# Routed expert weights split once in the shared stage and read from a ring of four places by register

### What is the reference?

```python
x = x + mixer(layernorm(x))                    # B=4, L=512, H=256
xt = layernorm(x).reshape(-1, 256)             # T = 2048 tokens
scores = sigmoid(xt @ w_router.T)              # E = 8
topk_w, topk_i = top_k(scores, 2); topk_w /= topk_w.sum(-1)
comb = zeros((T, 8)).at[arange(T)[:, None], topk_i].add(topk_w)
gate = silu(einsum('th,eih->tei', xt, wg))     # I = 640
up = einsum('th,eih->tei', xt, wu)
out = einsum('te,teh->th', comb, einsum('tei,ehi->teh', gate * up, wd))
out += einsum('tji,jhi->th', silu(einsum('th,jih->tji', xt, sg)) * einsum('th,jih->tji', xt, su), sd)
return x + out
```

### What was edited?

The eight routed experts are split once, within the shared stage: their fp32 weights come one by one into two staging places, in four parts of 960 columns; ScalarE makes the high part, and GpSimd (experts 2, 3 and 0) or VectorE (the others) the low part, between the steps of the shared stage. The split weights of experts 2 to 7 are written to DRAM (`split_d`); those of 0 and 1 stay in SBUF. In the routed stage a ring of four places in SBUF holds the split weights, expert e in place (10 - e) mod 4; SyncE loads experts 2 to 7 into it as places come free, and TensorE addresses the place through a register that it reads for each tile, and waits for the load with another. The tokens are no longer scattered into `slot_x`: the row numbers alone are, and GpSimd gathers the 128 rows of each tile from `xn2_d` by an indirect DMA, into two places in turn. The first tile's gate and up products are issued right behind the last shared down product, with its turned tokens in bank 3.

```diff
-        wres = rb("wres", [P, NE, WEXP])
-        over_split = [(1 + 4 * i, 2 + 4 * i) for i in range(NSH)]
-        early = over_split[0][-1] + 1
-        stage_at = (0, NE - 1)
-        stage = [wres[:, i, :] for i in stage_at]
-        picked = wres[:].rearrange("p e n -> p (e n)")[:, 0:TOPK * TILES * DM].rearrange("p (k t d) -> p k t d", k=TOPK, t=TILES)
+        ring = rb("ring", [P, PLACES, 2, WEXP], F32R)
+        place_of = lambda e: (10 - e) % PLACES
+        stage = [staging[:, i, :] for i in range(2)]
+        wh, wl = ([ring[:, 2 * i + 1, j, :] for i in range(NSH)] for j in range(2))
...
+        ORDER = (2, 3, 4, 5, 6, 7, 0, 1)
+        STORED = NE - 2
+        STAGE_OF = (1, 0, 0, 1, 0, 1, 0, 1)
+        LOW_BY_POOL = (0, 1, 6)
+        def part(j, i):
+            at = slice(i * PART, (i + 1) * PART)
+            home = ring[:, place_of(ORDER[j]) if j >= STORED else place_of(0)]
+            return stage[STAGE_OF[j]][:, at], home[:, 0, at], home[:, 1, at]
...
-            sp_.dma_start(stage[1], experts_d[NE + 1]).then_inc(stage_loaded[1], 16)
-            for e in range(NE):
-                if e not in stage_at and all(e not in pair_ for pair_ in over_split):
-                    sp_.dma_start(wres[:, e, :], experts_d[e]).then_inc(late_loaded if e == early else wres_loaded, 16)
+            def load_part(j):
+                if j >= 2:
+                    low, count = low_count(j - 2)
+                    sp_.wait_ge(low, count + 4)
+                sp_.dma_start(stage[STAGE_OF[j]], experts_d[ORDER[j]]).then_inc(part_loaded[STAGE_OF[j]], 16)
+            def save(j):
+                low, count = low_count(j)
+                for i in range(4):
+                    at = slice(i * PART, (i + 1) * PART)
+                    sp_.wait_ge(low, count + i + 1)
+                    sp_.dma_start(split_d[ORDER[j]][:, :, at], ring[:, place_of(0), :, at].bitcast(F32)).then_inc(part_saved[i], 16)
+            load_part(0)
...
+            sp_.dma_start(stage[0], experts_d[ORDER[1]]).then_inc(part_loaded[0], 16)
+            save(0)
+            sp_.dma_start(stage[1], experts_d[NE + 1]).then_inc(stage_loaded[1], 16)
+            save(1)
+            sp_.dma_start(stage[0], experts_d[ORDER[2]]).then_inc(part_loaded[0], 16)
             sp_.wait_ge(wl_ready, 2 * PIECES)
-            sp_.dma_start(wres[:, stage_at[1], :], experts_d[stage_at[1]]).then_inc(wres_loaded, 16)
-            sp_.wait_ge(down_step, CH * IT)
-            for e in over_split[0]:
-                sp_.dma_start(wres[:, e, :], experts_d[e]).then_inc(wres_loaded, 16)
-            sp_.wait_ge(rows_sent, 16 * TOPK * TILES)
-            sp_.dma_start(by_slot_tile, slot_row.rearrange("(s p) o -> s (p o)", p=P)).then_inc(rows_loaded, 16)
-            sp_.wait_ge(xg_sent, 16 * TOPK * TILES)
-            slot_tile = lambda d, n: d[bass.ds(n * P, P), :]
-            sp_.dma_start(xs_first, slot_tile(slot_x, 0)).then_inc(xs_loaded, 16)
-            sp_.dma_start(xs, slot_tile(slot_x, 1)).then_inc(xs_next_loaded, 16)
-            with sp_.Fori(2, SLOTS) as n:
-                sp_.wait_ge(xst_ps, n)
-                sp_.dma_start(xs, slot_tile(slot_x, n)).then_inc(xs_next_loaded, 16)
+            sp_.dma_start(stage[1], experts_d[ORDER[3]]).then_inc(part_loaded[1], 16)
+            for j in range(2, STORED):
+                save(j)
+                load_part(j + 2)
+                if j == 3:
+                    sp_.wait_ge(rows_sent, 16 * TOPK * TILES)
+                    sp_.dma_start(rows_f[:], slot_row.rearrange("(p s) o -> p (s o)", p=P)).then_inc(ring_loaded, 16)
+            def load_split(e):
+                sp_.wait_ge(ring_loaded, 16 * (e - 1))
+                sp_.dma_start(ring[:, place_of(e)].bitcast(BITS), split_d[e].bitcast(BITS)).then_inc(ring_loaded, 16)
+            for i in range(4):
+                sp_.wait_ge(part_saved[i], 16 * STORED)
+            for j in range(STORED, NE):
+                low, count = low_count(j)
+                sp_.wait_ge(low, count + 4)
+            load_split(2)
+            sp_.wait_ge(down_step, NSH * CH * IT)
+            load_split(3)
+            sp_.wait_ge(experts_ready, 3)
+            for e in range(PLACES, NE):
+                sp_.wait_ge(ry_ready, sp_.value_load(free_i[0:1, e - PLACES:e - PLACES + 1], min_val=1, max_val=SLOTS))
+                load_split(e)
...
+            def part_low(j):
+                _, count = low_count(j)
+                for i in range(4):
+                    whole, high, low = part(j, i)
+                    pool.wait_ge(part_high, 4 * j + i + 1)
+                    pool.tensor_tensor(low, whole, high.bitcast(F32), ALU.subtract).then_inc(pool_low, 1)
+            part_low(0)
+            part_low(1)
             pool.wait_ge(slots_ready, 1)
-            to_slot = lambda k, t: bass.IndirectOffsetOnAxis(ap=slot_i[:, k, t:t + 1], axis=0)
-            for b in range(TILES // SENT):
-                pool.wait_ge(xg_loaded, 16 * (b + 1))
-                for c in range(SENT):
-                    t = b * SENT + c
-                    for k in range(TOPK):
-                        pool.indirect_dma_start(slot_x, to_slot(k, t), xg[:, c, :], None).then_inc(xg_sent, 16)
             pool.wait_ge(rows_filled, 16)
-            pool.wait_ge(numbers_ready, 5)
             for t in range(TILES):
                 for k in range(TOPK):
-                    pool.indirect_dma_start(slot_row, to_slot(k, t), row_of[:, k, t:t + 1], None).then_inc(rows_sent, 16)
-            def split_low(n, i):
-                e = pool.value_load(expert_i[0:1, n:n + 1], min_val=0, max_val=NE - 1)
-                pool.wait_ge(w_high_ready[i], n + 1)
-                pool.tensor_tensor(piece(w_low, i), resident(e, i), piece(w_high, i).bitcast(F32), ALU.subtract).then_inc(w_low_ready[i], 1)
+                    pool.indirect_dma_start(slot_row, bass.IndirectOffsetOnAxis(ap=slot_i[:, k, t:t + 1], axis=0), row_of[:, k, t:t + 1], None).then_inc(rows_sent, 16)
+            def fetch(n):
+                if n >= 2:
+                    pool.wait_ge(xst_ps, n - 1)
+                pool.indirect_dma_start(xs[:, n % 2, :], None, xn2_d, bass.IndirectOffsetOnAxis(ap=slot_token[:, n:n + 1], axis=0)).then_inc(xs_loaded[n % 2], 16)
...
-            split_low(0, HALF1)
-            split_low(1, HALF1)
-            split_low(0, DOWN1)
-            pool.wait_ge(rows_ready, 1)
+            for i in range(2):
+                pool.wait_ge(xn2_saved[i], 16 * TILES // 2)
+            pool.wait_ge(rows_ready, 2)
+            fetch(0)
+            fetch(1)
+            part_low(6)
+            fetch(2)
+            fetch(3)
             for n in range(SLOTS):
-                if n + 2 < SLOTS:
-                    split_low(n + 2, HALF1)
+                if n + 4 < SLOTS:
+                    fetch(n + 4)
                 send(n)
-                if n + 1 < SLOTS:
-                    split_low(n + 1, DOWN1)
...
+            def part_high_of(j, i):
+                whole, high, low = part(j, i)
+                act.wait_ge(part_loaded[STAGE_OF[j]], 16 * sum(STAGE_OF[x] == STAGE_OF[j] for x in range(j + 1)))
+                if j < STORED or ORDER[j] == 0:
+                    if j:
+                        act.wait_ge(part_saved[i], 16 * j)
+                else:
+                    act.wait_ge(down_step, CH * IT)
+                act.activation(high, whole, ACT.Copy).then_inc(part_high, 1)
+            def shared_and_split(par, q, items, first=False):
+                parts = [(j, i) for j in items for i in range(4)]
+                for i in range(IT):
+                    hidden(par, q, i, first)
+                    if i:
+                        for j, at in parts[(i - 1) * len(items):i * len(items)]:
+                            part_high_of(j, at)
...
-            def split_high(n, i, e, loads=None):
-                if loads is not None:
-                    act.wait_ge(late_loaded, loads)
-                if i >= DOWN0:
-                    act.wait_ge(ry_ps, n)
-                elif not isinstance(n, int) or n:
-                    act.wait_ge(ru_ps, 2 * n if i == HALF1 else 2 * n - 1)
-                act.activation(piece(w_high, i), resident(e, i), ACT.Copy).then_inc(w_high_ready[i], 1)
...
+            shared_and_split(0, 3, (0, 2), one_a_step(2))
             add_shared(0, CH - 1)
-            shared(1, 0, None)
-            with dve.Fori(1, CH) as q:
-                shared(1, q, (1, q - 1))
-            def expert_of(n):
-                return dve.value_load(expert_i[0:1, bass.ds(n, 1)], min_val=0, max_val=NE - 1)
-            def tile_split_low(n, i, e):
-                dve.wait_ge(w_high_ready[i], n + 1)
-                dve.tensor_tensor(piece(w_low, i), resident(e, i), piece(w_high, i).bitcast(F32), ALU.subtract).then_inc(w_low_ready[i], 1)
+            gated(1, 0, 0)
+            for i in range(1, IT):
+                gated(1, 0, i)
+                part_low(3, i - 1)
```

(168 more changed lines are left out.)

108 lines of the change are left out of this document (24 added, 84 removed).

### Where does the old version spend its time?

How to read it: one execution, slowest core, us unless ns; L and a number is a source line. 1 busy time by engine, 2 the same in 40 slices (tenths; PEclk the granted TensorE clock), 3 DMA queues, 4 the chain that set the end, 5 groups by cost and what they waited for, 6 DMA issues and landing times.

```text
span 749.4 us, 14402 instructions
## 1 busy us (share of the span) xinstructions
PE 643.1 (86%) x4079; PEld 568.9 (76%) x4079; DVE 566.3 (76%) x909; ACT 435.7 (58%) x821; POOL 377.2 (50%) x323
## 2 busy tenths in 40 slices
PE   3959989989989789999999978898898898889830
PEld 2647768868877667888888868888888888888820
DVE  6767888897887467764344449999999999999935
ACT  3654764764673242342223248888888888888821
POOL 2024254154164200144467717777778778778734
PEclk9989999999999679999999999999999999999985
DMA  9700000000000073022282042111110111111036
GB/s 319 273 1 1 8 15 8 9 14 7 7 14 15 15 317 126 22 79 84 78 322 58 0 162 92 42 36 34 42 42 28 42 42 34 36 42 35 28 129 229
DMA packets 30676, 54.12 MB, mean 72 GB/s; under 512 B 4525, under 2 KB 26836, under 8 KB 29236
## 3 DMA queue, kind: packets, MB, share of 16 engines
q1 hardware_dynamic: 25924, 40.49, 15.4%
q0 software_dynamic: 4432, 9.33, 3.6%
q10 hardware_dynamic: 288, 3.93, 1.3%
HBM read 35.08 MB, written 18.65 MB: 72 GB/s over the span
## 4 chain that ended last, share of the span: by engine, by line
PE 55%; DVE 18%; issue 13%; ACT 5%; DVEq 5%; DMA 2%; POOL 0%; ACTq 0%; SPq 0%; POOLq 0%
PE bank L1317 14%; PE bank L1319 12%; PE bank L1318 12%; DVE x2l L1244 5%; PE bank L1435 3%; DVEq L1239 3%; DVE rhl L1254 2%; PE bank L1426 2%; PE bank L1410 1%; DVE res L1310 1%; PE bank L1418 1%; ACT xc L566 1%; DVE gate L1077 1%; DVE hl L1079 1%; DVE xsl L1248 1%
## 5 line engine op out<-in xcount | busy, mean ns | idle before, releaser
L1244 DVE TENSOR_TENSOR x2l<-wres,x2h 128x768 fp32r<-128x768 f32 x117 | 185.5, 1611 | 11.9 <-ACT x2h L765 11.2
L496 POOL TENSOR_TENSOR x2l<-wres,x2h 128x512 fp32r<-128x512 f32 (+1 forms) x78 | 153.3, 1966 | 69.6 <-ACT x2h L765 68.6
L765 ACT ACTIVATE x2h<-wres 128x768 fp32r (+2 forms) x195 | 155.6, 839 | 1.7 <-issue 1.0
L1317 PE MATMUL bank<-x2h,xsh 128*128 128x256 f32 (+1 forms) x312 | 102.9, 330 | 28.3 <-DVE xsl L1248 28.2
L1319 PE MATMUL bank<-x2h,xsl 128*128 128x256 f32 (+1 forms) x312 | 95.8, 307 | 0.0
L1318 PE MATMUL bank<-x2l,xsh 128*128 128x256 f32 (+1 forms) x312 | 95.6, 306 | 0.0
L1317 PEld LDWEIGHTS bank<-x2h,xsh 128*128 128x128 f32 x312 | 58.6, 188 | 38.0 <-issue 35.0
L484 POOL DMA_INDIRECT slot_x<-xg,slot_i x32 | 34.7, 1083 | 85.7 <-DVE slot_i L1181 47.3
L701 ACT ACTIVATE hh<-gate 128x512 fp32r<-128x512 f32 x40 | 25.3, 632 | 76.1 <-DVE gate L1077 76.1
L1317 PE MATMUL bank<-x2h,wh 128*128 (+1 forms) x160 | 63.7, 398 | 1.9 <-DVE wl L1198 1.7
L1318 PE MATMUL bank<-x2l,wh 128*128 (+1 forms) x160 | 63.4, 396 | 0.0
(11 more groups left out here) (247 smaller groups left out, 1766.1 us busy)
## 6 DMA issues: line engine op xcount, KB each, us to landing
wres<-experts_dram SPq DMA_DIRECT2D x8, 1920.0 KB, 12.7
slot_x<-zero SPq DMA_DIRECT2D x1, 4992.0 KB, 22.7
xg<-slot_x SPq DMA_DIRECT2D x38, 128.0 KB, 2.0
wres<-chosen_y SPq DMA_DIRECT2D x16, 256.0 KB, 5.4
wres<-experts_dram ACTq DMA_DIRECT2D x2, 1920.0 KB, 9.3
xn_d<-xn SPq DMA_DIRECT2D x16, 128.0 KB, 1.7
xg<-xn_d SPq DMA_DIRECT2D x8, 256.0 KB, 2.7
out_dram<-res SPq DMA_DIRECT2D x8, 256.0 KB, 4.4
```

The lines of the kernel that those rows point to most:

```text
L496: pool.tensor_tensor(piece(w_low, i), resident(e, i), piece(w_high, i).bitcast(F32), ALU.subtract).then_inc(w_low_ready[i], 1)
L765: act.activation(piece(w_high, i), resident(e, i), ACT.Copy).then_inc(w_high_ready[i], 1)
L1244: dve.tensor_tensor(piece(w_low, i), resident(e, i), piece(w_high, i).bitcast(F32), ALU.subtract).then_inc(w_low_ready[i], 1)
L1317: pe.matmul(out, ah, bh, start=start, stop=False)
```

### How long did it take before?

| | |
|---|---|
| time, median of 3 | 748.59 us (747.32 to 751.49) |
| the profiled execution | 751.18 us, span 749.4 us |
| PE busy, DVE, ACT, POOL | 643.1, 566.3, 435.7, 377.2 us |
| `x2l<-wres,x2h` on DVE (L1244) and on POOL (L496) | 185.5 us in 117, 153.3 us in 78 |
| `x2h<-wres` on ACT (L765) | 155.6 us in 195 |
| granted TensorE clock from 280 to 720 us | 1.00 |
| DMA | 54.12 MB, mean 72 GB/s |

### What did the forecast say?

VectorE's weight split was taken to set the routed tile's period, with TensorE close behind (6.25 of 6.96 us) and full in the shared stage; 748.6 - 14 - 4 + 2 = 732 us, predicted as 731, range 712 to 752.

### What happened to the run time?

The kernel now needs 1.5% more time.

The change made the kernel slower: 762.22 us (758.16 to 762.71) against 749.99 us for the kernel before, a ratio of 1.0152 (95% interval 1.0119 to 1.0184). The profiled execution's span is 760.8 us, 11.4 us longer than the 749.4 us of before.

A forecast was written before the change was run, and what follows sets the result against it.

The forecast's parts named there:

- 14 us gained in the routed stage: Routed stage, 39 tiles: removing VectorE's split frees 0.71 us a tile, register loads take back 0.35, leaving about 14 us.
- 4 us at the change of stages: Between shared and routed stages, TensorE busy 15.2 of 20 us: the early first tile should give back about 4 us.
- 2 us lost in the shared stage: Last group of the shared stage, where two experts are split: late weights may cost 2 us.
- the splits fit between its steps: Shared stage, TensorE full, VectorE busy 8.0 and ScalarE 6.2 of 20 us: splits fit between the steps.
- late weights: Shared stage's last group, with two experts split: weights arriving late may cost 2 us.
- 0.35 us a tile exposed: Routed tile on TensorE: three register loads, 0.9 us if nothing hides them, leave 0.35 us after partly hiding behind queued matmuls.
- The way that I named for a slower end: Routed stage: register loads in full plus address operations without room cost 27 us, ending at 774 us; slower given 0.16.
- 15 address operations of 0.034 us a tile: Routed stage, slower case: address operations by register find no room and cost 0.5 us a tile.
- the register loads show in full: Routed stage, slower case: loads of 0.9 us a tile hide nowhere, 0.2 us a tile above the kernel before.

### Why was the prediction wrong?

I forecast 731 us from three terms: 14 us gained in the routed stage, 4 us at the change of stages, 2 us lost in the shared stage. (From 748.6 us they add up to 732.6; the 731 has no working of its own.) The changed kernel took 762.22 us, 1.52% more than the 749.99 us before.

**The main cause is GpSimd's subtraction beside VectorE's routing arithmetic.** In the first two groups of the shared stage GpSimd makes eight low parts of 128 x 960, 2.2 to 3.0 us each, while VectorE computes the routing in operations of 0.2 to 0.4 us between the shared steps. Each subtraction holds one VectorE operation until it ends: one on 8 numbers a partition took 1.77 us, a 128-wide product 2.39 us instead of 0.41. VectorE had no slack there, so the steps came late and TensorE waited: that stretch takes 61.5 us, against 45.9 us before. With these eight subtractions cut to 8 columns (so that the low parts of two experts are left out), and all other new work and traffic kept, the kernel took 747.18 us and the stretch 46.3 us. With ScalarE's copies and the stores of the same experts cut instead, it took 762.71 us, no less than the changed kernel, and the stretch 59.2 us.

**The step that failed: "the splits fit between its steps".** I put the cost of the splits at nothing but for 2 us in the last group; in the first two groups they cost 15.6 us. I read the room from the window of 380 to 400 us, where VectorE is busy for 8.0 of 20 us. I also took the shared stage to begin at about 300 us; its first product is at 267.3 us, and its first 50 us are the full ones. The first splits are placed in the first two groups, and there the kernel before has VectorE busy for 18.09 of 24 us (296 to 320 us), with the rest of its time waits within the steps. In the six later groups the splits did fit, with low parts of 1.16 us on VectorE, but for the last step. That one comes 6.05 us after the step before and not 4.14, as GpSimd's subtractions for expert 0 hold VectorE's last operation of a step for 2.63 us instead of 0.69. So the 1.9 us lost there match my 2 us by luck: I had expected late weights. The room was read from the wrong stretch, and I counted an engine's work only against its own time, not against the engine that it holds up. The Trainium skill, page "SBUF — State Buffer", section "SBUF: two separate sides", says that VectorE and GpSimd share a pair of ports under a lock that one holds for its whole instruction, against VectorE operations in a two-port mode or with two SBUF inputs. By that rule a 0.2 us operation waits for up to a whole 2.3 us subtraction, and the trace agrees: the 128-wide product, with two SBUF inputs, takes 2.39 us instead of 0.41. The 1.77 us operation ends 0.03 us behind GpSimd's; it has one SBUF input, and whether it ran in a two-port mode is not shown. And a reduction at 309.26 us, inside the same subtraction, takes its usual 0.29 us.

**The routed stage: right mechanism, wrong size.** That VectorE's splitting set a tile's period, and that the register loads on TensorE would take part of the gain back, is as I said. I left 0.35 us a tile exposed of 0.9 us for three loads; measured is 0.59 us (22.4 us over 38 tiles), where VectorE had cost 0.70. So 4.2 us were gained and not 14. The size fails for two reasons. I counted the 0.30 us of the load alone, though the kernel before shows what goes with it (line view of L1239, 560 to 600 us, duration ns min/median/max):

```profile
L1239 DVEq FUSED_REGOPS  x18: 57/190/190, 562.1 to 597.6; - x18
```

And loads do not hide alike: the one in the middle of a tile costs nothing, while the two at the head follow one another, and at every second head a loop branch, each about 0.75 us with its register steps and check and the times between, and the sequencer is only some 1.5 us ahead. With the two packed into one the kernel took 747.41 us, 14.8 us less, and the 39 tiles 243.3 us instead of 257.9.

**The change of stages** gave 1.0 us and not 4: TensorE stands idle for 2.67 us before the first routed tile. The last low part ends at 458.81 us, and both register loads stand behind the wait for it, so that nothing hides them (458.96 to 460.49 us).

**The way that I named for a slower end did not happen.** I had counted 15 address operations of 0.034 us a tile as a danger. There are about 26 of 0.047 us (149 in 40 us), and they fit beside the matmuls, which follow each other at 0.17 and 0.12 us as before. Nor did the register loads show in full. The traffic, 89.9 MB instead of 54.1, had no price that shows in the changed kernel, and the tail of 29.5 us is the same.

The two costs were each shown alone. They were not removed together, so what the idea would give without both is open; 15.0 and 14.8 us lie in different stages.

### What carries over to other kernels?

Before work is put into an idle engine, look at the very stretch where it will run, and at the engine that shares something with it: each 2.3 us operation of GpSimd beside VectorE's 0.2 us operations cost 1.9 us here, as VectorE had no slack; what it costs where VectorE has slack was not measured by itself. Count register loads on TensorE where they stand: in mid-stream they are free, of two in a row at a tile's head the second cost 0.4 us a tile, and packing both numbers in one load took that back. When an engine leaves the critical path, ask what stands just behind it: here a wait of 0.70 us a tile gave way to one of 0.59.

### What did the runs show of the hardware?

- A GpSimd subtraction of two SBUF operands (128 x 960, 2.3 us) held not only VectorE operations with two SBUF inputs but also one with a single SBUF input and a constant (1.77 us on 128 x 8), but a reduction in its midst took its usual 0.29 us, and a reciprocal in another 0.25 us. The hold works both ways: the GpSimd subtraction at 289.93 us, started beside a VectorE operation, took 3.00 us instead of 2.3.
- A register load on TensorE's sequencer takes 0.30 us, and about 0.75 us with the register steps of 0.15 and 0.04 us, the check of 0.02 us and the times between them; an address made from a register cost 0.05 us on the sequencer and nothing that shows on TensorE.
- A low part of 960 columns takes VectorE 1.16 us and GpSimd 2.3 us, and on the full VectorE of the first two groups the first lengthened that stretch by 1.4 us (11.4 us for eight) and the second by 1.9 (15.2 us for eight).
